# Idle expert tiles add to different blocks of tokens, and the low parts of expert weights are made in six pieces

**Profile.** The page is one execution under the profiler, slowest core; times in us unless marked ns, Lnnn a source line. Parts: engine busy times, 40 slices in busy tenths (PEclk is TensorE's granted clock), DMA queues, the critical chain, the costliest instruction groups (busy, mean ns, idle before and its releaser), DMA issues. The chain is left out here.

```text
span 1674.5 us, 23871 instructions
## 1 busy us (share of the span) xinstructions
PE 1441.1 (86%) x7122; PEld 1150.0 (69%) x7131; DVE 1018.5 (61%) x2127; ACT 785.9 (47%) x1491; POOL 565.8 (34%) x584
## 2 busy tenths in 40 slices
PE   1457787887999999999977999999999976299995
PEld 1346555666888888888866888888888853278884
DVE  6886766554666666666666666666666666863331
ACT  2545454454554545454544545455454535353432
POOL 1133434323323332333321342342333210165553
PEclk8579897999999999999988999999999998599998
DMA  5201000010000000001002001000000019046564
GB/s 176 101 26 38 26 13 0 1 60 32 20 13 31 19 31 13 19 31 41 31 1 82 20 13 31 19 31 13 31 19 13 1 54 387 31 79 116 101 109 67
DMA packets 56303, 81.10 MB, mean 48 GB/s; under 512 B 3440, under 2 KB 32624, under 8 KB 56256
## 3 DMA queue, kind: packets, MB, share of 16 engines
q1 hardware_dynamic: 47520, 60.07, 10.5%
q0 software_dynamic: 8736, 20.45, 7.0%
HBM read 61.90 MB, written 18.61 MB: 48 GB/s over the span
## 5 line engine op out<-in xcount | busy, mean ns | idle before, releaser
L667 POOL TENSOR_SCALAR probs<-probs,row_sum_inv 128x512 f32<-128x512 f32 x256 | 175.8, 693 | 462.6 <-DVE row_sum_inv L1399 462.6
L970 ACT ACTIVATE probsT_hi<-ps 128x512 fp32r<-128x512 f32 x256 | 150.6, 589 | 238.5 <-PE ps L1882 238.5
L943 ACT ACTIVATE probs<-masked_scores,neg_max 128x512 f32<-128x512 f32 x256 | 184.7, 722 | 31.3 <-DVE neg_max L1380 30.2
L1411 DVE TENSOR_TENSOR probsT_lo<-ps,probsT_hi 128x512 fp32r<-128x512 f32 x256 | 176.5, 690 | 29.5 <-ACT probsT_hi L970 25.6
L1380 DVE CUSTOM_DVE_ANT_0 masked_scores<-ps,penalty 128x512 f32<-128x512 f32 x256 | 174.9, 684 | 32.0 <-DVE x_tok L1441 14.8
L1882 PE MATMUL ps<-ident,probs 128*128 128x128 f32 x1024 | 154.5, 274 | 1.8 <-DVE probsT_lo L1411 1.0
L1882 PEld LDWEIGHTS ps<-ident,probs 128*128 128x128 f32 x1024 | 128.4, 142 | 35.9 <-DVE probsT_lo L1411 1.4
L1441 DVE SCALAR_TENSOR_TENSOR x_tok<-ps,y_gate,x_tok 128x512 f32<-128x512 f32 x128 | 96.1, 751 | 63.9 <-PE ps L1723 62.0
L1427 DVE TENSOR_TENSOR oT_lo<-ps,oT_hi 128x512 fp32r<-128x512 f32 x64 | 44.3, 692 | 139.9 <-ACT oT_hi L982 139.9
L1721 PE MATMUL ps<-kT_hi,qT_hi 128*128 128x512 f32 x256 | 109.9, 429 | 6.9 <-DVE neg_max L1380 3.9
L1721 PE MATMUL ps<-xT_hi,wq_hi 128*128 128x512 f32 x256 | 111.4, 435 | 0.4 <-PE ps L1744 0.4
(11 more groups left out here) (322 smaller groups left out, 3416.2 us busy)
## 6 DMA issues: line engine op xcount, KB each, us to landing
wq_raw<-in_L_xattn_Wq SPq DMA_DIRECT2D x16, 512.0 KB, 3.3
wo_raw<-in_L_xattn_Wo SPq DMA_DIRECT2D x16, 512.0 KB, 3.4
x_tok<-in_x SPq DMA_DIRECT2D x4, 1024.0 KB, 7.5
gate_up<-in_fside_BxS2xS SPq DMA_DIRECT2D x4, 1024.0 KB, 5.5
out_y<-x_tok SPq DMA_DIRECT2D x4, 1024.0 KB, 8.8
expert_raw<-in_L_ffn_gate_w SPq DMA_DIRECT2D x8, 512.0 KB, 8.4
expert_raw<-in_L_ffn_up_w SPq DMA_DIRECT2D x8, 512.0 KB, 8.7
expert_raw<-in_L_ffn_down_w SPq DMA_DIRECT2D x8, 512.0 KB, 8.8
```

What stands on the lines that cost most here:

```text
L667: ins = G.tensor_scalar(pr[h][:, i, :], pr[h][:, i, :], rinv[h][:, i:i + 1], 1.0, ALU.mult, ALU.mult)
L943: A.activation(pr[h][:, i, :], sm[i][:, :], ACT.Exp, bias=nbias[h][:, i:i + 1], scale=-1.0, accum_out=rsum[h][:, i:i + 1]).then_inc(s_exp[ ...
L970: A.activation(pTh[:, i, :], ps[:, 2 + i % 2, :], ACT.Copy).then_inc(s_pth, 1)
L1411: V.tensor_tensor(pTl[:, i, :], ps[:, 2 + i % 2, :], F32R_AS_F32(pTh[:, i, :]), ALU.subtract).then_inc(s_ptl[i % 2], 1)
```

**Old kernel.**

| what | value |
|---|---|
| median of 3 runs | 1671.76 us (1670.48 to 1674.28) |
| the profiled execution | 1676.24 us, its span 1674.5 us |
| busy share of the span | PE 86%, DVE 61%, ACT 47%, POOL 34% |
| GpSimd's instruction for one gather where it runs freely | 1.06 us |
| GpSimd's instruction for one scatter where it runs freely | 1.55 to 1.59 us |
| a scatter from issue to landing | 4.5 / 4.9 / 5.4 us (min, median, max) |
| transposes of two gathered tiles in the steady part (starts 1636.30 and 1641.16 us) | 4.86 us apart |
| `expert_lo` instruction | 8 times, 3.35 us each |

**Reference program.**

```python
var = jnp.mean(xf * xf, axis=-1, keepdims=True)
router_in = norm_w * (xf * jax.lax.rsqrt(var + EPS)).astype(flat.dtype)
probs = jax.nn.softmax(router_in @ router_w.T, axis=-1)
topw, topi = jax.lax.top_k(probs, TOP_K)                       # TOP_K = 2
topw = topw / jnp.sum(topw, axis=-1, keepdims=True)
cw = jnp.zeros((T, E), flat.dtype).at[jnp.arange(T)[:, None], topi].add(topw)
g = jnp.einsum('td,edf->tef', flat, gate_w)
u = jnp.einsum('td,edf->tef', flat, up_w)
expert_out = jnp.einsum('tef,efd->ted', jax.nn.silu(g) * u, down_w)
y = jnp.einsum('td,te->td', expert_out, cw) * SCALE
x = x + jnp.tanh(g_ffn[1]) * y.reshape(B, S, Dm)
```

**Modification.** The token that an empty row of an idle tile names was the lane's number, the same for all idle tiles; it is now the lane's number plus 128 times the tile's number modulo 8. The line that marked every idle tile as an edge goes, so that among the idle tiles only the first, where the expert's number steps, is an edge. The subtraction that makes the low part of one expert's weights is issued as six instructions of 512 columns, back to back.

```diff
+PIECES = 6
+    iota_i = buf(pr_, "iota_idle_token", [P, 5, 8], FP32)
+        G.iota(iota_i[:, :, :], pattern=[[0, 5], [P, 8]], base=1, channel_multiplier=1, **small)
...
         def expert_lo(e):
             s = NE - 1 - e
             dve.wait_ge(s_whi, e + 1)
-            V.tensor_tensor(w_lo[:, s, :], w_raw[s][:, :], F32R_AS_F32(w_hi[:, s, :]),
-                            ALU.subtract).then_inc(s_wlo, 1)
+            for c in range(0, WROW, WROW // PIECES):
+                part = slice(c, c + WROW // PIECES)
+                ins = V.tensor_tensor(w_lo[:, s, part], w_raw[s][:, part], F32R_AS_F32(w_hi[:, s, part]), ALU.subtract)
+            ins.then_inc(s_wlo, 1)
...
-        V.tensor_scalar(idle[:, :], iota_l[:, 0:NTILE], tiles_to[:, NE - 1:NE], iota_p[:, :], ALU.is_gt, ALU.mult)
+        V.scalar_tensor_tensor(idle[:, :], iota_l[:, 0:NTILE], tiles_to[:, NE - 1:NE],
+                               iota_i[:, :, :].rearrange("p a b -> p (a b)")[:, 0:NTILE], ALU.is_gt, ALU.mult)
...
         ch.link(V.tensor_tensor(tedge[:, 1:], tstep[:, 1:], tstep[:, 0:NTILE - 1], ALU.max))
-        ch.link(V.scalar_tensor_tensor(tedge[:, 1:], texf[:, 1:NTILE], NE - 0.5, tedge[:, 1:], ALU.is_ge, ALU.max))
```

**Forecast.** Expert stage bound three ways: GpSimd's delayed gathers in the first tiles, TensorE mid-stage (4.86 us a tile), chained scatter waits at the end. Terms -5.4 - 3.7 + 0.35 + 0.5 + 0.15 = -8.1 us: 1663.7 us, range 1660.5 to 1668.0.

**Effect.** The edit hardly moved the run time (-0.46%).

The changed kernel takes 1665.65 us (median of 20 runs, 1659.80 to 1668.64), the kernel before 1672.83 us (20 runs). The ratio is 0.9954 with a 95% interval of 0.9946 to 0.9961. On 1672.83 us that is -7.7 us, between -9.0 and -6.5 (the two medians lie 7.2 us apart). The profiled executions have spans of 1664.5 and 1674.5 us.

What follows compares the result with a forecast made beforehand.

Steps and rivals of the forecast that it cites:

- a wait for a landing less at the end: Kernel's end: the last idle tile's scatter goes at about 1662.7 instead of 1668.10, -5.4 us.
- GpSimd gets in sooner in the first tiles: First expert tiles: pieces cut about 10 us of GpSimd delays to under 2; TensorE regains at most 3.7 us.
- a boundary between instructions lets GpSimd through: First tiles: GpSimd seems to get in between VectorE instructions, so 0.6 us pieces help; if not, 1667.4 us.
- what the longer low parts cost TensorE: First tiles: product starts 0.14 us after its weights' low part, each +0.35 us longer; TensorE may lose 0.5 us.
- The small terms: First low part, before the router's last batch, +0.35 us; extra iota ahead of a VectorE wait, +0.15 us.
- The way to a slower kernel: First tiles and tail: GpSimd shut out, TensorE delayed 8 x 0.35, tail unshortened: about 1675 us; chance of slower 0.02.

**Why the prediction held, and where its steps were off.**

It said 1663.7 us from a kernel of 1671.76, -8.1 us; measured were 1665.65 us and -7.7 us (-9.0 to -6.5) against a kernel before of 1672.83 us.

**The main cause: a wait for a landing less at the end.** The prediction read three idle tiles from the spacing of the scatters and took one scatter-to-scatter wait off the end, -5.4 us. That step held. In the traces the last scatter starts 5.41 us after the third last instead of 11.13: -5.72 us, of which some 0.3 us is a landing that happened to be quicker. With the idle tiles' change alone the distance was 5.61 us and the kernel 4.9 us faster (2.0 to 7.7). With every idle tile's wait put back and their tokens still different, the distance in one trace was 10.76 us and a landing still took 4.5 us or more, so it is the waits and not the addresses. What makes the different addresses needed is stated by the Trainium skill (DMA: Bandwidth & Descriptors, Rules for kernel authors): an accumulating DMA reads its destination and writes it later, and another's write that lands in between is lost, so overlapping ones have to wait for each other's semaphore. No run here shows a lost addition.

**The second cause: GpSimd gets in sooner in the first tiles.** Predicted was that the pieces cut about 10 us of GpSimd's delays to under 2 and give TensorE back at most 3.7 us, less 0.5 for the longer low parts. Measured: the delays fell to 1.4 us in all, and the eight tiles from the fourth to the twelfth went from 42.62 to 39.70 us, -2.92. The six pieces alone, with the idle tiles as before, gave -3.7 us (-5.9 to -1.5) in one comparison and -0.7 (-3.8 to +2.5) in another; the intervals overlap, and -2.6 us, the stage's gain less the 0.34 us that the pieces cost ahead of it, lies in both. Their traces took 39.69 and 41.13 us for the eight tiles; in the second one a scatter took 3.89 us.

**The step that held only in part: that a boundary between instructions lets GpSimd through.** Whole low parts delayed a gather until 0.93 us after their end. With two pieces of 1.7 us GpSimd entered at the boundary each time it began in the first piece; with six of 0.6 us it entered at the next boundary in all cases but one in four traces, where a scatter took 3.89 us. With twelve of 0.34 us (one trace) it entered at the first boundary once, and then was kept out to the end of the low part four times in a row; the last three of these instructions took 4.45 to 5.51 us, the eight tiles 47.43 us, and the one execution 1675.27 us. The prediction gave no reason to stop at six: that this number was small enough is luck. The Trainium skill (SBUF — State Buffer, SBUF: two separate sides) describes the pair of ports that VectorE and GpSimd share as a lock that a VectorE instruction with two SBUF inputs holds for the whole instruction against a GpSimd instruction that reads SBUF. The low part has two SBUF inputs, and the gathers and scatters take their row numbers from SBUF. The delays by whole and half low parts agree with it, at about 0.94 us (gather) and 1.5 us (scatter) from VectorE's end to GpSimd's. By that rule alone twelve pieces would have delayed GpSimd least; the measurement says otherwise and decides.

**A term sized too low: what the longer low parts cost TensorE.** Predicted 0.5 us, measured about 0.8: two stalls of 0.4 us, at products whose weights' low part now takes 3.70 instead of 3.35 us. The prediction read the 0.14 us from the low part's end to the product as slack, and it was none: in the changed kernel, where the low part does hold the product up, 0.13 us lie between them too. With two pieces (3.42 us) the stalls were 0.1 us each, with twelve (4.10 us) 0.7 each, so all of the added length comes back as a stall. It would be worth saving, but two pieces did not make the kernel faster than six (ratio 0.9954 both): the eight tiles took 40.23 us, since then a gather came 0.4 us late.

**The small terms.** The first low part, on the chain ahead of the router's last batch, is 0.34 us longer (3.70 for 3.36), and one iota more made VectorE wait 0.66 instead of 0.51 us; +0.35 and +0.15 had been predicted. The way to a slower kernel, GpSimd shut out as before and the tail no shorter, did not come about with six pieces; with twelve GpSimd was shut out, while the last scatter still came 5.63 us after the third last.

**What to carry to other kernels.**

Where the end of a kernel is a chain of transfers that each wait for the one before, look first for those that move nothing of use: giving them places of their own took one wait for a landing, 5.5 to 5.7 us, off the end. Cutting a long VectorE instruction to let GpSimd's DMA instructions through helped here with two and with six pieces and not with twelve: measure GpSimd's instructions in the trace, because too many pieces can shut it out for the whole run of them. Before lengthening an instruction by a third of a microsecond, look how much earlier than needed it ends. A short time from its end to the start of what waits for it is not slack: here it was 0.14 us where nothing stalled and 0.13 us where the wait was real, and the added 0.35 us came back as a stall of 0.4 us once in two tiles.

**What the runs showed of the hardware that was not expected.**

Back-to-back VectorE subtractions of two SBUF operands can act on GpSimd's DMA instructions like one long instruction when they are short. Among pieces of 128x256 (about 0.34 us apart) one of the last five GpSimd instructions that began inside a low part got in at the first boundary (it took 1.64 us), and the other four were held to the end of the last piece (the longest took 5.51 us). Pieces of 128x512 (0.60 us apart) held one of all those in four traces so (3.89 us), and pieces of 128x1536 (1.7 us) let it in at their boundary. What decides whether it gets in at a boundary was not settled: the one scatter that was shut out among six pieces began at 1482.01 us, within the 0.1 us in which a piece ended and the next one began, but another, at 1479.20 us, began as close to such a point and lost only 0.5 us.
